# Six output additions of a fused block: from VectorE to ScalarE copies and accumulating DMAs

**Trace summary.** How to read it: one execution, slowest core, us unless ns; L and a number is a source line. 1 busy time by engine, 2 the same in 40 slices (tenths; PEclk the granted TensorE clock), 3 DMA queues, 4 the chain that set the end, 5 groups by cost and what they waited for, 6 DMA issues and landing times.

```text
span 84.5 us, 1867 instructions
## 1 busy us (share of the span) xinstructions
PE 78.0 (92%) x678; PEld 63.6 (75%) x678; DVE 73.1 (86%) x240; ACT 43.2 (51%) x77; POOL 20.5 (24%) x35
## 2 busy tenths in 40 slices
PE   2999999999999998999999999999999999999900
PEld 2996554359958885698856878999999768999800
DVE  0479999979997999999999999999999989999430
ACT  4213599799979999999976581500300003000030
POOL 3000601950595984334362400000000000000000
PEclk9999999999999999999999999999999999999998
DMA  0999941221049999999879640000000004485156
GB/s 20 304 319 286 292 103 46 43 38 43 9 79 174 178 182 184 182 190 172 152 129 176 118 87 0 4 0 0 0 8 0 0 0 123 129 228 148 35 165 173
DMA packets 12920, 9.55 MB, mean 113 GB/s; under 512 B 1136, under 2 KB 10736, under 8 KB 12912
## 3 DMA queue, kind: packets, MB, share of 16 engines
q0 software_dynamic: 2304, 4.20, 29.5%
q1 hardware_dynamic: 9792, 4.86, 22.0%
q10 hardware_dynamic: 816, 0.39, 1.6%
HBM read 3.15 MB, written 2.10 MB: 62 GB/s over the span
## 4 chain that ended last, share of the span: by engine, by line
DVE 45%; PE 38%; issue 5%; DMA 4%; ACT 1%; DVEq 1%; SPq 1%
PE psO L504 8%; DVE PR L747 8%; PE psF L476 7%; DVE TREE L752 5%; DMA x_sb<-in_L_attn_x_dram 4%; PE psM L456 4%; PE psF L504 4%; DVE HP L775 4%; PE psT L432 3%; DVE h L780 3%; DVE MT L703 3%; DVE rb L675 3%; DVE xT_lo L655 2%; DVE ra L672 2%; DVE sq L686 2%
## 5 line engine op out<-in xcount | busy, mean ns | idle before, releaser
L352 ACT ACTIVATE g_sb<-psF,b_sb 128x512 f32<-128x512 f32 x30 | 20.4, 693 | 19.1 <-PE psF L483 18.3
L504 PE MATMUL psO<-w_sb,g_sb 128*128 128x128 f32 x96 | 13.2, 275 | 0.0
L504 PEld LDWEIGHTS psO<-w_sb,g_sb 128*128 128x128 f32 x96 | 12.2, 192 | 0.7 <-issue 0.5
L479 PE MATMUL psF<-xT_hi,w_hi 128*128 128x512 f32 x24 | 10.9, 454 | 0.0
L622 DVE BATCH_NORM_STATS2 stats<-x_sb 128x6 f32<-128x128 f32 x32 | 6.9, 274 | 3.9 <-DMA x_sb<-in_L_attn_x_dram 3.9
L248 POOL DMA_DIRECT2D x_sb<-xn x8 | 7.2, 904 | 10.4 <-DMA x_sb<-b_sb 10.4
L483 PE MATMUL psF<-xT_lo,w_hi 128*128 128x512 f32 x24 | 9.5, 395 | 0.0
L480 PE MATMUL psF<-xT_hi,w_lo 128*128 128x512 f32 x24 | 9.5, 395 | 0.0
L244 POOL DMA_DIRECT2D x_sb<-b_sb x8 | 9.0, 1241 | 0.3 <-issue 0.3
L456 PE MATMUL psM<-xT,wmT 128*32 128x256 f32 x128 | 7.7, 382 | 0.4 <-DVE MT L703 0.2
L504 PEld LDWEIGHTS psT<-w_sb,g_sb 128*128 128x128 f32 x64 | 7.4, 192 | 0.2
(11 more groups left out here) (90 smaller groups left out, 142.1 us busy)
## 6 DMA issues: line engine op xcount, KB each, us to landing
x_sb<-b_sb POOLq DMA_DIRECT2D x8, 256.0 KB, 5.2
x_sb<-xn POOLq DMA_DIRECT2D x8, 256.0 KB, 4.7
x_sb<-in_L_attn_x_dram SPq DMA_DIRECT2D x7, 256.0 KB, 4.6
out_dram<-x_sb SPq DMA_DIRECT2D x14, 128.0 KB, 2.0
w_sb<-in_L_ffn_w_dram SPq DMA_DIRECT2D x2, 256.0 KB, 4.7
b_sb<-in_L_ffn_b_dram SPq DMA_DIRECT2D x1, 256.0 KB, 8.5
out_dram<-x_sb ACTq DMA_DIRECT2D x2, 128.0 KB, 2.5
x_sb<-in_L_attn_x_dram SPq DMA_DIRECT2D x1, 128.0 KB, 2.5
```

The source lines that it names most:

```text
L352: nc.scalar.activation(g_sb[:, c, j], f_bank(j, c), ACT.Gelu, bias=b1_sb[:, c:c + 1]).then_inc(gelu_ready, 1)
L479: nc.tensor.matmul(bank, w1_hi[:, cols], xT_hi[:, slot(j)], start=True, stop=False)
L504: nc.tensor.matmul(o_cols(j, g), g_sb[:, c, j, g * P:(g + 1) * P], w2_sb[:, c], start=first, stop=False, skip_group_check=True)
```

**Old kernel.**

- median of 3 runs: 85.87 us (85.81 to 86.31)
- the profiled execution: 86.33 us, span 84.5 us
- TensorE (PE) busy: 78.0 us, 92% of the span
- VectorE (DVE) busy: 73.1 us, 86%
- ScalarE (ACT) busy: 43.2 us, 51%
- GpSimd (POOL) busy: 20.5 us, 24%
- chain that ended last: DVE 45%, PE 38%, issue 5%, DMA 4%

**Computes.**

```python
xn  = layernorm(x)                                  # x: 16 sequences x 256 x 128, float32
# attention branch: 2x2 matrices per position, prefix products along the sequence
r   = rms_norm(xn);  M = (r @ W_m.T).reshape(B, T, 32, 2, 2)
M   = M / max(norm(M), 1e-6)
h   = prefix_matmul(M) @ v_vec                      # B, T, 64
a   = xn + out_scale * (h @ W_proj.T)
# feed-forward branch
f   = gelu(xn @ w1 + b1) @ w2 + b2
out = x + a + f
```

**Patch.** For batches 0 to 2, ScalarE copies each half of the finished banks (128x512 float32) into a part of g_sb that the second layer has already read, and GpSimd's queue accumulates that copy into x_sb by one DMA of 256 KB. SyncE's stores wait for the DMA's landing. The second layer of tile 6 waits for ScalarE's copies of psO. VectorE's six additions go. The last batch is taken as before. The orders of work on ScalarE, TensorE and VectorE are written anew throughout; the ends of the three are shown here.

```diff
@@ sync
                 for r in range(2):
-                    sp.wait_ge(y_ready[b], r + 1)
+                    sp.wait_ge(y_added[b][r], 16)
                     store(sp, b, r)
@@ gpsimd
+            def add_output(b, r):
+                js = slice(NT * b, NT * (b + 1))
+                for j in range(NT * b, NT * (b + 1)):
+                    pool.wait_ge(xn_added[j], 16)
+                pool.wait_ge(y_taken, 2 * b + r + 1)
+                pool.dma_start(x_sb[:, js, 2 * r:2 * r + 2].rearrange("p h g d -> p h (g d)"),
+                               g_sb[:, r, NT * b].rearrange("p (h n) -> p h n", h=NT),
+                               accum_op=ALU.add).then_inc(y_added[b][r], 16)
...
             add_xn(NJ - 1)
+            for b in range(NB - 1):
+                for r in range(2):
+                    add_output(b, r)
@@ scalar
+            def take_output(b, r):
+                act.wait_ge(turned, G * (2 if b == 0 else 3))
+                nc.scalar.copy(g_sb[:, r, NT * b], O_BANKS[b][:, r]).then_inc(y_taken, 1)
...
             gelus(6)
-            gelus(7)
+            gelus(7, (0, 1, 2))
+            take_output(0, 0)
+            take_output(0, 1)
+            gelus(7, (3,))
+            take_output(1, 0)
+            take_output(1, 1)
+            take_output(2, 0)
+            take_output(2, 1)
             output_last(0)
             output_last(1)
@@ tensor
                 if j == 6 and 0 in blocks:
-                    pe.wait_ge(y_ready[0], 2)
+                    pe.wait_ge(y_taken, 2)
...
-            ffn_out(2, (0, 1))
-            ffn_in(7, (0, 1))
+            ffn_in(7, (0,))
+            ffn_out(2, (0,))
+            ffn_in(7, (1,))
+            ffn_out(2, (1,))
+            ffn_in(7, (2,))
             ffn_out(2, (2, 3))
             ffn_out(3)
-            ffn_in(7, (2,))
             ffn_out(4)
             ffn_out(5)
             project(0, (0, 1))
@@ vector
-            def output(b, r):
-                dve.wait_ge(turned, G * (2 if b == 0 else 3))
-                for j in range(NT * b, NT * (b + 1)):
-                    dve.wait_ge(xn_added[j], 16)
-                out_b = x_sb[:, NT * b:NT * (b + 1), 2 * r:2 * r + 2].rearrange("p h g d -> p h (g d)")
-                nc.vector.tensor_tensor(out_b, O_BANKS[b][:, r].rearrange("p (h n) -> p h n", h=NT), out_b,
-                                        ALU.add).then_inc(y_ready[b], 1)
...
             normalise_M(3)
-            step(scans[0], 2)
-            step(ups[3])
-            step(scans[0])
-            step(ups[3])
-            step(scans[0])
-            step(ups[3])
-            step(scans[0], 7)
-            step(ups[3], 3)
-            step(scans[1], 6)
-            output(0, 0)
-            step(scans[1], 2)
-            output(0, 1)
-            step(scans[1], 9)
-            output(1, 0)
-            step(scans[1], 3)
-            output(1, 1)
-            step(scans[1], 4)
-            output(2, 0)
-            step(scans[1], 8)
-            output(2, 1)
+            step(scans[0], 12)
+            step(ups[3], 6)
+            step(scans[1], 32)
             output_last(2)
             output_last(3)
```

More of the change, by code:

```diff
@@ L135, in block_kernel @@
         f1_done, gelu_ready = sem("f1_done"), sem("gelu_ready")
-        y_ready = [sem(f"y_ready{b}") for b in range(NB)]
+        y_taken, y_ready = sem("y_taken"), sem("y_ready")
+        y_added = [[sem(f"y_added{b}_{r}") for r in range(2)] for b in range(NB - 1)]
         turned = sem("turned")
@@ L225, in _ @@
                 for r in range(2):
-                    sp.wait_ge(y_ready[b], r + 1)
+                    sp.wait_ge(y_added[b][r], 16)
                     store(sp, b, r)
             for g in range(2, G):
-                sp.wait_ge(y_ready[NB - 1], g - 1)
+                sp.wait_ge(y_ready, g - 1)
                 store_sequence(sp, g)
@@ L371, in _ @@
             floors(0)
+            gelus(0, (0, 1))
             take_xT(1)
-            gelus(0, (0, 1))
+            gelus(0, (2, 3))
             squares(0)
-            gelus(0, (2, 3))
-            gelus(1, (0, 1))
+            gelus(1, (0,))
             normalise_x(2)
@@ L379, in _ @@
             hi_part(2)
+            gelus(1, (1,))
             take_xT(2)
@@ L382, in _ @@
             take_xT(3)
-            gelus(1, (2,))
+            gelus(1, (2, 3))
+            normalise_x(6)
+            squares(1)
             floors(1)
+            gelus(2, (0, 1))
             floors(2)
-            gelus(1, (3,))
-            squares(1)
-            gelus(2, (0, 1))
+            gelus(2, (2,))
             hi_part(4)
-            gelus(2, (2, 3))
+            take_xT(4)
+            gelus(2, (3,))
+            gelus(3, (0,))
             hi_part(5)
-            gelus(3, (0,))
-            take_xT(4)
-            gelus(3, (1,))
+            gelus(3, (1, 2))
             take_xT(5)
-            gelus(3, (2, 3))
-            normalise_x(6)
+            normalise_x(7)
+            gelus(3, (3,))
             squares(2)
             gelus(4, (0, 1))
-            normalise_x(7)
-            gelus(4, (2,))
             hi_part(6)
-            gelus(4, (3,))
+            gelus(4, (2, 3))
+            hi_part(7)
+            gelus(5, (0, 1))
             take_xT(6)
-            gelus(5, (0,))
-            hi_part(7)
             take_xT(7)
-            gelus(5, (1, 2))
+            gelus(5, (2, 3))
             squares(3)
-            gelus(5, (3,))
             gelus(6)
-            gelus(7)
+            gelus(7, (0, 1, 2))
[6 more added lines that the diff above has]
+            take_output(2, 1)
             output_last(0)
@@ L544, in _ @@
             keep_clock(BRIDGE)
-            ffn_in(0, (0,))
+            ffn_in(0, (0, 1, 2))
             transpose_x(1)
-            ffn_in(0, (1,))
+            ffn_in(0, (3,))
+            matrices(0)
+            ffn_in(1, (0,))
             transpose_floors(0)
-            matrices(0)
-            ffn_in(0, (2, 3))
-            ffn_in(1)
+            ffn_in(1, (1, 2))
             ffn_out(0, (0,))
@@ L555, in _ @@
             transpose_x(3)
-            ffn_out(0, (2, 3))
+            ffn_out(0, (2,))
+            ffn_in(1, (3,))
+            ffn_out(0, (3,))
             matrices(1)
             ffn_in(2, (0, 1))
+            transpose_x(4)
             transpose_floors(1)
-            transpose_x(4)
             ffn_in(2, (2, 3))
+            ffn_out(1, (0,))
+            ffn_in(3, (0,))
             transpose_x(5)
-            ffn_in(3, (0, 1))
-            ffn_out(1, (0,))
-            ffn_in(3, (2, 3))
+            ffn_in(3, (1, 2))
+            ffn_out(1, (1,))
+            ffn_in(3, (3,))
             matrices(2)
-            ffn_in(4, (0, 1))
+            ffn_in(4, (0,))
             transpose_floors(2)
+            ffn_in(4, (1,))
             transpose_x(6)
-            ffn_out(1, (1,))
             ffn_in(4, (2, 3))
             transpose_x(7)
-            ffn_in(5, (0,))
+            ffn_in(5, (0, 1))
             ffn_out(1, (2,))
-            ffn_in(5, (1, 2))
+            ffn_in(5, (2, 3))
             matrices(3)
-            ffn_in(5, (3,))
-            ffn_in(6, (0,))
+            ffn_in(6, (0, 1))
             ffn_out(1, (3,))
-            ffn_in(6, (1,))
+            ffn_in(6, (2,))
             transpose_floors(3)
-            ffn_in(6, (2, 3))
-            ffn_out(2, (0, 1))
-            ffn_in(7, (0, 1))
+            ffn_in(6, (3,))
+            ffn_in(7, (0,))
[3 more added lines that the diff above has]
+            ffn_in(7, (2,))
             ffn_out(2, (2, 3))
             ffn_out(3)
-            ffn_in(7, (2,))
             ffn_out(4)
@@ L833, in output_last @@
                 nc.vector.tensor_tensor(x_sb[:, NJ - NT:NJ, g], LAST_BANKS[g][:, 0:NT * D].rearrange("p (h d) -> p h d", h=NT),
-                                        x_sb[:, NJ - NT:NJ, g], ALU.add).then_inc(y_ready[NB - 1], 1)
+                                        x_sb[:, NJ - NT:NJ, g], ALU.add).then_inc(y_ready, 1)
             def first_states():
@@ L866, in _ @@
             scaled_mean(1)
-            normalise_x(0, (0, 1))
+            normalise_x(0)
             reciprocal_sd(2)
-            normalise_x(0, (2, 3))
+            mean_squares(0, mv[:, 0:2, :, 1])
             scaled_mean(2)
-            mean_squares(0, mv[:, 0:2, :, 1])
-            normalise_x(1)
             bn(2, range(G))
+            normalise_x(1, (0, 1))
             bn(3, range(G))
+            normalise_x(1, (2, 3))
+            aggregate(3)
             bn(4, (0, 1))
-            aggregate(3)
+            step(early)
             bn(4, (2, 3))
             step(early)
-            bn(5, range(G))
+            bn(5, (0, 1))
+            step(early)
+            bn(5, (2, 3))
+            step(early)
             bn(6, (0, 1))
@@ L887, in _ @@
             step(early)
[L888 to L894, removed]
             scaled_mean(3)
-            step(norms[0], 2)
+            step(norms[0], 6)
             step(late)
```

(68 more changed lines are left out.)

**Outcome.** New time over old: 1.070, so slower.

The changed kernel takes 92.33 us (median of 4 runs, 91.42 to 92.46), against 86.09 us for the kernel before on the same chip: a ratio of 1.070, 95% interval 1.064 to 1.075. Its profiled execution took 91.42 us, with a span of 89.4 us against 84.5. It is the fastest of the four, while the profiled execution of the kernel before (86.33 us) lies 0.2 us above its median, so the traces show 4.9 us of the 6.2 us between the medians.

The account below looks back on a forecast made before the run. Bound: accumulations, then SyncE's in-order stores: 81.9 + 1.8 + 2.3 = 86.0 us for the last landing against 84.1 before, some 1.9 us more, less a few tenths. Predicted 87.3 us, range 84.9 to 89.3.

Parts of the forecast that it names:

- the new DMAs end after TensorE: End of the kernel: the sixth accumulation lands at about 81.9 us, later than TensorE's end at 80.4.
- the path that sets the end: After the sixth landing at 81.9 us: SyncE's in-order stores, 1.8 us of issues and 2.3 us to land, ending at 86.0.
- VectorE's freed 4.1 us: Six VectorE additions of 0.69 us each go, where VectorE already finishes early; their removal shortens nothing there.
- the new orders close 0.5 to 1 us of TensorE's gaps: Over the whole run, the new orders squeeze only small gaps that TensorE has left, 0.5 to 1 us.
- the sixth accumulation lands at 81.9 us: GpSimd's queue: start at about 70 us, 4.7 us to the first landing, then 5 x 1.43 us.
- four issues of 0.45 us and one landing of 2.3 us: SyncE behind the sixth landing: two stores of batch 2 and two last ones, 1.8 us, then 2.3 us to land.
- can add another microsecond: End of the kernel: twelve stores share the engines with the accumulations, which can add another microsecond.
- a quicker landing: GpSimd's queue: an accumulation that lands alone sooner than 4.7 us takes a microsecond away.
- an accumulation costs 1.43 us: Each 256 KB accumulation takes 1.43 us, from 183 GB/s in a stretch that holds nothing else.
- the stores' wait for the landings: SyncE stores in order, so the last four stores are issued behind the sixth accumulation's landing at 81.9 us.

**Why the prediction was right in its direction and wrong in its size.**

The change replaced six VectorE additions by ScalarE copies and six accumulating DMAs of 256 KB. It was forecast at 87.3 us, with a range up to 89.3, and measured 92.33 us, a ratio of 1.070 (1.064 to 1.075). The direction came out, and so did one reason for it, that the new DMAs end after TensorE; the path that sets the end was wrong.

The main cause: the six accumulations add 11.0 us of work for the sixteen DMA engines to 7.9 us of stores, in the last stretch of the kernel. The engines are full from 71.3 to 88.3 us, while TensorE ends at 79.6. With these six DMAs left out, the kernel takes 85.79 us, the same as before (ratio 0.999, 0.996 to 1.002); with the same six DMAs added idly to the old kernel, it takes 91.44 us (ratio 1.063, 1.057 to 1.069).

Point by point:

- That VectorE's freed 4.1 us lie in a stretch where VectorE ends early and so shorten nothing: right. VectorE's wait for the last projection grew from 1.36 to 2.52 us, and the changed kernel without its accumulations is no faster than the one before.
- That the new orders close 0.5 to 1 us of TensorE's gaps: not seen. With the accumulations left out TensorE ended 0.44 us earlier in the traces, but the trace of the kernel before is of an execution of 86.33 us, 0.4 us above the median of 85.89 measured beside this run, and the median times did not differ clearly (85.79 against 85.89 us). The new orders with VectorE's additions put back took 87.59 us (ratio 1.020); in that trace TensorE waits 1.5 us until VectorE has emptied the PSUM banks psO.
- That the sixth accumulation lands at 81.9 us: near, and partly by luck. The first was issued at 69.47 us, half a microsecond sooner than reckoned, and landed after 4.8 us, as reckoned (4.7), but each further one took longer than the 1.43 us reckoned. The last packets are seen between 82.5 and 83 us.
- That behind that landing stand only four issues of 0.45 us and one landing of 2.3 us, and that the twelve stores "can add another microsecond" by sharing the engines: this step failed. It took the end as a chain through one landing and treated the stores as if most of them would pass beside the accumulations; even the one microsecond was set off against a quicker landing. They did not pass: at 80 us, 0.20 MB of 2.1 MB had been stored, where the kernel before had stored 1.46 MB at 80.6. The 1.26 MB put off takes 4.6 us at the 275 GB/s of the stretch from 84 to 86.5 us. The sum that fits is one of work: 18.9 us of engine time from 71.3 us, divided by the share of 1.10 at which the engines stood when only accumulations ran in the kernel before, takes 17.2 us and ends at 88.5; the last packets are seen at about 88.3.
- That an accumulation costs 1.43 us: mis-sized. That was elapsed time in a stretch whose DMA share stood at 1.10, with pieces of 2 KB; in engine time it is 1.57 us. The new ones, in pieces of 1 KB, cost 11.0 / 6 = 1.84 us, or 1.67 us elapsed at the same share. They are slower with nothing beside them too: 158 GB/s from 71.3 to 74.2 us, against 183. Laid out in pieces of 2 KB they cost 9.5 / 6 = 1.58 us, and the kernel took 90.62 us (ratio 1.057). By an estimate from the same sum, (6 x 1.57 + 7.6) / 1.10 = 15.5 us from 71.3, the end would have come at 86.8 us, 1.7 us sooner than the 88.5 above: the smaller part of the loss.
- That the loss comes by way of the stores' wait for the landings: a small part only. With the accumulations sent into a tile that nobody reads, so that no store waits for them, the kernel still took 90.59 us (ratio 1.055). With each accumulation halved and all waits kept, it took 86.97 us (ratio 1.013).

How the two queues shared the engines is told by the trace: from 74.2 to 80 us, with work in both, the accumulations held 100.9% of the engines' time and the stores got 14.8%. The Trainium skill, "DMA: Bandwidth & Descriptors", section "Issuing engines are not separate DMA queues", says that DMAs started by ScalarE, SyncE and GpSimd all run on the same sixteen engines and interleave. The traces here agree: SyncE's stores took 4.3 us to land instead of 2.0 while GpSimd's queue was full.

Accumulating moves fewer bytes in a full stretch than storing does: 183 GB/s in the old kernel between 26 and 36 us, where only accumulations ran, against 275 GB/s for stores between 84 and 86.5 us of the changed one. The Trainium skill, "Collectives: The Full Stack", section "The bandwidth ceiling: the fold count and why AG ≠ RS ≠ AR", puts the lower rate of a ReduceScatter, against an AllGather, down to its second source read, and gives about a factor of two. Here the factor is 1.5 (accumulations in 2 KB pieces against stores), and no run separated the read from the rest.

Not tried: a plain copy of the same bytes in place of the accumulation, which would say how much of the 1.84 us the adding costs.

**What to carry to other kernels.**

Before work is moved from a compute engine to DMAs, add up the engine time of all DMA traffic from the moment the new DMAs can start to the end of the kernel, old stores included, divide it by the share at which full engines stand in the trace (1.10 here), and compare it with the time that the compute path leaves; the later of the two is the estimate of the end. Here the question was not when the last new DMA lands but what traffic it pushes back: half of the new bytes cost 1.1 us, all of them cost 6.2. A saving on an engine that waits at the end (1.36 us before the change) was worth nothing here: the changed kernel without its accumulations took 85.79 us, against 85.89 before.

**What the runs showed of the hardware that was not expected.**

- Accumulations from SBUF to SBUF paid for short pieces: 1.84 us of the sixteen engines for 256 KB in 1 KB pieces, 1.58 us in 2 KB pieces. The Trainium skill, "DMA: Bandwidth & Descriptors", section "Why small descriptors are slow (HBM only)", says that transfers within SBUF do not suffer that penalty; for accumulations at these sizes the measurement says otherwise.
- Issuing a store took longer where the stores before it were slow to land. The queue of SyncE took 1148 ns at the median for one of the twelve stores, against 479 ns in the kernel before. From the trace's lists of the instructions of the store line, the changed kernel and then the changed kernel with halved accumulations:

```profile
L203 SPq DMA_DIRECT2D out_dram<-x_sb x12: 392/1148/1501, 74.2 to 85.9; - x12
...
DMA to landing us min/median/max: 2.0/4.7/7.3
```

```profile
L203 SPq DMA_DIRECT2D out_dram<-x_sb x12: 393/494/747, 74.4 to 81.0; - x12
...
DMA to landing us min/median/max: 2.0/2.6/3.4
```

  The columns in the middle are the shortest, the median and the longest in ns. Full engines alone do not do it: with halved accumulations the DMA share stood at 1.00 to 1.06 in every 2 us from 74 to 84 us, and the median issue took 494 ns. With the accumulations sent into a tile that nobody reads, it was 1160 ns, at a median landing of 6.0 us. What the queue waits for is not shown.
